# Q, K and V by Strassen's seven half-size products, with the attention of all tiles ahead of projection and FFN

## The edit

Nine of the twelve group products of Q, K and V (K of group 1, V of all groups, Q and K of groups 2 and 3) go over to Strassen's seven products (Winograd's form). The x of a group and a weight are each taken as 2x2 blocks. GpSimd makes four sums of x per group and the last two sums of each weight (128x2048), VectorE the first two sums of each weight. A "set" is seven products of one bank each, half of a group product. ScalarE copies p1 and p5 (and p6 for V) from PSUM, VectorE and GpSimd add them up in f32 to four results. All groups now use one q_fm and one k_fm. The attention outputs of all tiles are kept; projection and FFN come after, with wo in wq's memory and the sign weights in wk's, and x read again into freed memory. GpSimd does the softmax's last product; ScalarE's exp goes by head with the maximum as bias. The first four tiles' probabilities, too, are transposed by DMA, and tiles 4 to 7 of x are cast by their loading DMA.

```diff
+DUOS = [("k", 1), ("v", 0), ("v", 1), ("q", 2), ("k", 2), ("q", 3), ("k", 3), ("v", 2), ("v", 3)]
+DUO = {d: i for i, d in enumerate(DUOS)}
+STEPS = ("p1", "p6", "p2", "p7", "p5", "p4", "p3")
...
         def tensor_program(e):
+            def multiply(i, bank, x_of, w_of):
+                w, g, pair = set_of(i)
+                for m in range(1 if w == "v" else 2):
+                    for k in range(4):
+                        if w == "v":
+                            mm = e.matmul(bank[:, :], x_of(k), w_of(k), start=(k == 0), stop=(k == 3))
+                        else:
+                            at = (2 * pair + m) * 128
+                            mm = e.matmul(bank[:, m * 256:(m + 1) * 256], w_of(k)[:, at:at + 128], x_of(k),
+                                          start=(k == 0), stop=(k == 3))
+                return mm
...
+                elif name == "p6":
+                    e.wait_ge(gp_s, 4 * g + 2)
+                    e.wait_ge(dve_w[w], 2)
+                    mm = multiply(i, take(name, i), x_summed(2), w_summed(2))
...
+                elif name == "p7":
+                    e.wait_ge(gp_s, 4 * g + 3)
+                    e.wait_ge(gp_w[w], 1)
+                    mm = multiply(i, take(name, i), x_summed(3), w_summed(3))
...
+                elif name == "p4":
+                    e.wait_ge(gp_w[w], 2)
+                    mm = multiply(i, take(name, i), x_plain(1, 1), w_summed(4))
...
+            for u in range(2, 8):
+                q1(u)
+            duo("k", 1)
+            duo("v", 0)
+            group(scores, 1)
+            duo("v", 1, lambda: group(attn_out, 0))
+            duo("q", 2)
+            duo("k", 2, lambda: group(attn_out, 1))
+            duo("q", 3, lambda: group(scores, 2))
+            duo("k", 3)
+            duo("v", 2, lambda: group(scores, 3))
+            duo("v", 3, lambda: group(attn_out, 2))
+            for t in range(NT - 1):
                 out_proj(t)
                 for f in ffn_in_slot(t):
                     ffn(f)
+                if t < GT:
+                    attn_out(3 * GT + t)
...
         def vector_program(e):
+            def c12(i):
+                e.wait_ge(pe_step["p3"], i + 1)
+                e.wait_ge(gp_u4, i + 1)
+                e.tensor_tensor(place(i, 1, 0), as_placed(i, bank_of("p3", i)[:, :]), as_placed(i, u2[i % 2][:, :]),
+                                ALU.add).then_inc(dve_c12, 1)
...
         def gpsimd_program(e):
+            def s3(g):
+                e.tensor_tensor(even(x_sum(g, 3)), x_half(g, 0, 0), x_half(g, 0, 1), ALU.subtract).then_inc(gp_s, 1)
...
+            def t3(w):
+                e.wait_ge(dve_w[w], 2)
+                e.tensor_tensor(w_sum(w, 3), w_sum(w, 2), w_block(w, 0, 0), ALU.subtract).then_inc(gp_w[w], 1)
...
+            def add_set(i):
+                if set_of(i)[0] == "v":
+                    e.wait_ge(act_p1, i + 1)
+                    e.wait_ge(act_p6, V_SETS.index(i) + 1)
+                    e.tensor_tensor(u2[i % 2][:, :], u2[i % 2][:, :], p1[:, :], ALU.add).then_inc(gp_u2, 1)
+                e.wait_ge(act_p5, i + 1)
+                e.wait_ge(dve_u3, i + 1)
+                wait_for_place(e, i)
+                e.tensor_tensor(place(i, 1, 1), as_placed(i, p5[:, :]), as_placed(i, u3[i % 2][:, :]),
+                                ALU.add).then_inc(gp_c22, 1)
+                e.wait_ge(*u2_made(i))
+                e.tensor_tensor(u2[i % 2][:, :], u2[i % 2][:, :], p5[:, :], ALU.add).then_inc(gp_u4, 1)
...
+            s1(1)
+            s2(1)
+            s3(1)
+            s4(1)
+            softmax_out(0)
+            softmax_out(1)
+            t3("k")
+            softmax_out(2)
+            t4("k")
+            softmax_out(3)
+            duo("k", 1)
+            t3("v")
+            t4("v")
+            for t in range(3 * GT, NT):
+                x_stage(t)
+            duo("v", 0)
+            s1(2)
+            s2(2)
+            duo_and_softmax("v", 1, GT)
+            s3(2)
+            s4(2)
+            t3("q")
+            t4("q")
+            duo("q", 2)
+            s1(3)
+            s2(3)
+            s3(3)
+            s4(3)
             for i in range(KC):
                 wf_stage(i)
+            duo("k", 2)
+            duo_and_softmax("q", 3, 2 * GT)
+            duo("k", 3)
```

More of the change, by code:

```diff
@@ new lines, in tiles_s, with tiles_a, halves, duo @@
+    def tiles_s(g):
+        return [("S", t) for t in range(GT * g, GT * g + GT)]
+    def tiles_a(g):
+        return [("A", i) for i in range(2 * GT * g, 2 * GT * (g + 1))]
+    def halves(stage, t):
+        return [(stage, 2 * t), (stage, 2 * t + 1)]
+    def duo(w, g, tiles=()):
+        i = 2 * DUO[w, g]
+        first = [(step, i) for step in STEPS]
+        return first[:2] + list(tiles) + first[2:] + [(step, i + 1) for step in STEPS]
+    u = [("T", i) for i in range(8)] + [("QK", n) for n in range(15)]
@@ new lines, in bank_order @@
+    u += [("X", 0), ("X", 1), ("QK", 15), ("Q1", 0)] + tiles_s(0)
+    u += [("Q1", 1), ("X", 2), ("X", 3)] + [("Q1", n) for n in range(2, 8)]
+    u += duo("k", 1) + duo("v", 0) + tiles_s(1) + duo("v", 1, tiles_a(0))
+    u += duo("q", 2) + duo("k", 2, tiles_a(1)) + duo("q", 3, tiles_s(2)) + duo("k", 3)
+    u += duo("v", 2, tiles_s(3)) + duo("v", 3, tiles_a(2))
+    for t in range(NT - 1):
+        u += halves("O", t)
+        for f in ffn_in_slot(t):
+            u += halves("F", f)
+        if t < GT:
+            u += halves("A", 3 * GT + t)
@@ new lines, in build_program, with u2_read @@
+        gp_u2, gp_u4, gp_c22 = sem("gp_u2"), sem("gp_u4"), sem("gp_c22")
+        gp_w = {w: sem(f"gp_w{w}") for w in "qkv"}
+        def qk_evicted(n):
+            return (act_qk if n % 2 == 0 else dve_qk), n // 2 + 1
+        V_SETS = [i for i in range(2 * len(DUOS)) if DUOS[i // 2][0] == "v"]
+        QK_SETS = [i for i in range(2 * len(DUOS)) if DUOS[i // 2][0] != "v"]
+        def u2_read(i):
+            if i in V_SETS:
+                return act_p6, V_SETS.index(i) + 1
+            return dve_u2, QK_SETS.index(i) + 1
@@ L249, in zeros @@
                 for _ in range(n):
[L250 to L258, removed]
+                    e.matmul(bank_of("T", 7)[:, :], pT_early[:, 0:128], pT_early[:, 0:512], start=True, stop=True)
             def transpose_cast(j):
-                e.wait_ge(gp_cast, j + 1)
+                e.wait_ge(d_xs[j], 16)
                 bank = take("X", j)[:, :].bitcast(BF16)
@@ L284, in by_piece, with k0 @@
                             mm.then_inc(pe_qk, 1)
+            def k0(n):
+                m = n % 8
+                bank = take("QK", n)
+                for k in range(KC):
+                    mm = e.matmul(bank[:, :], wk[:, k * D + m * 128: k * D + (m + 1) * 128],
+                                  xfm[0][:, k * 512:(k + 1) * 512],
+                                  start=(k == 0), stop=(k == KC - 1))
+                mm.then_inc(pe_qk, 1)
             def q1(u):
@@ L314, in scores @@
             def scores(t):
                 g, j = divmod(t, GT)
[L316 to L321, removed]
-                        e.wait_ge(*qk_evicted(n))
+                if j == 0 and g == 0:
+                    for n in (6, 7, 14, 15):
+                        e.wait_ge(*qk_evicted(n))
@@ L323, in scores @@
+                if j == 0 and g == 1:
+                    e.wait_ge(act_q1, 4)
+                    e.wait_ge(dve_q1, 4)
+                if j == 0 and g >= 1:
+                    done = 2 * DUO["k", g] + 2
+                    for evicted_by in (dve_c11, gp_c22, dve_c21, dve_c12):
+                        e.wait_ge(evicted_by, done)
                 bank = take("S", t)
@@ L367, in out_proj @@
                     for k in range(KC):
-                        mm = e.matmul(bank[:, :], ao[t % 2][:, k * 128:(k + 1) * 128],
+                        mm = e.matmul(bank[:, :], ao[t][:, k * 128:(k + 1) * 128],
                                       wo[:, k * D + hf * 512: k * D + (hf + 1) * 512],
@@ L385, in ffn, with duo, group @@
                     mm.then_inc(pe_f, 1)
+            def duo(w, g, tiles=None):
+                i = 2 * DUO[w, g]
+                for name in STEPS:
+                    if tiles and name == STEPS[2]:
+                        tiles()
+                    step(name, i)
+                for name in STEPS:
+                    step(name, i + 1)
+            def group(what, g):
+                for t in range(GT * g, GT * g + GT):
+                    what(t)
             zeros(ZEROS[0])
@@ L448, in tensor_program @@
             ffn(LAST)
-        def sq1_no(t):
-            return SQUARES.index(("c", t)) + 1
         SQUARES = []
-        for t in range(NT - 2):
+        for t in range(NT - 1):
             done = ffn_in_slot(t - 1)
@@ new lines, in keep_p6, with keep_p5 @@
+            def keep_p6(i):
+                e.wait_ge(pe_step["p6"], i + 1)
+                if i >= 2:
+                    e.wait_ge(dve_c12, i - 1)
```

(244 more changed lines are left out.)

675 lines of the change are left out of this document (313 added, 362 removed).

## What the kernel has to compute

```python
q = (src @ Wq + bq).reshape(B, nb, bs, H, dk)      # B=8, S=2048, D=1024, H=8, dk=128, bs=64, nb=32
k = (src @ Wk + bk).reshape(B, nb, bs, H, dk)
v = (src @ Wv + bv).reshape(B, nb, bs, H, dk)
scores = jnp.einsum('bnqhd,bnkhd->bhnqk', q, k) * dk ** (-0.5)
probs = jax.nn.softmax(scores, axis=-1)
out = jnp.einsum('bhnqk,bnkhd->bnqhd', probs, v).reshape(B, S, D)
attn = out @ Wo + bo
x = _layernorm(x + attn)
x = _layernorm(x + jnp.einsum('bsi,oi->bso', x, jnp.sign(weight)))
```

## Baseline

| what | before |
|---|---|
| time, median of 3 runs | 318.83 us (318.47 to 320.31) |
| the profiled execution's own time | 318.82 us |
| its span on the slowest core | 317.1 us (cores 314.9 to 317.1) |
| granted TensorE clock, cores | 0.993 to 0.998 of full |
| TensorE matmul busy | 302.8 us (95%) |
| VectorE / ScalarE / GpSimd busy | 143.5 / 156.7 / 76.5 us |
| share of TensorE in the chain that ended last | 91% |

### Profiler output for the unedited kernel

How to read it: one execution, slowest core, us unless ns; L and a number is a source line. 1 busy time by engine, 2 the same in 40 slices (tenths; PEclk the granted TensorE clock), 3 DMA queues, 4 the chain that set the end, 5 groups by cost and what they waited for, 6 DMA issues and landing times.

```text
span 317.1 us, 5914 instructions; the slowest of 8 cores (314.9 to 317.1 us)
## 1 busy us (share of the span) xinstructions
PE 302.8 (95%) x1962; PEld 148.5 (47%) x1962; DVE 143.5 (45%) x336; ACT 156.7 (49%) x256; POOL 76.5 (24%) x87
## 2 busy tenths in 40 slices
PE   4789999999999999999999999999999999999991
PEld 1634458844444444444444444444444444444441
DVE  0412047547345772321415543153415665754655
ACT  0403044223684454455445745537346728765595
POOL 2990052299110002002001311121111214312000
PEclk9999999999999999999999999999999999999998
DMA  6999999999999945204735432320323343435135
GB/s 168 200 163 176 249 214 157 186 171 171 152 167 206 155 97 129 52 2 102 181 69 149 68 132 52 132 51 16 120 50 89 95 134 92 117 101 172 37 100 198
DMA packets 51980, 40.23 MB, mean 127 GB/s; under 512 B 41432, under 2 KB 41456, under 8 KB 51952
## 3 DMA queue, kind: packets, MB, share of 16 engines
q0 software_dynamic: 10432, 26.22, 38.5%
q1 hardware_dynamic: 41376, 13.39, 22.3%
q10 hardware_dynamic: 144, 0.26, 0.2%
HBM read 34.09 MB, written 8.39 MB: 134 GB/s over the span
## 4 chain that ended last, share of the span: by engine, by line
PE 91%; DMA 5%; DVE 1%; issue 1%; ACT 1%; POOL 0%; DVEq 0%; ACTq 0%; SPq 0%; POOLq 0%
PE pb L309 23%; PE pb L340 18%; PE pb L368 18%; PE pb L382 17%; PE pb L280 7%; PE pb L295 4%; DMA wq_sb<-wq 4%; PE pb L328 2%; PE pb L355 2%; DMA row<-x 2%; DVE row L770 1%; PE pb L264 0%; POOL wq_sb L929 0%; PE pb L256 0%; DVE bns L774 0%
## 5 line engine op out<-in xcount | busy, mean ns | idle before, releaser
L340 PE MATMUL pb<-wv_sb,xfm 128*128 128x512 bf16 x256 | 58.0, 380 | 0.0
L368 PE MATMUL pb<-wo_sb,ao 128*128 128x512 bf16 x256 | 57.9, 379 | 0.0
L382 PE MATMUL pb<-swt_sb,cT 128*128 128x512 bf16 (+2 forms) x264 | 57.4, 373 | 0.0
L965 POOL TENSOR_TENSOR row<-row,bo_bc 128x1024 f32<-128x1024 f32 x16 | 38.3, 2408 | 54.8 <-DVE pn L707 47.0
L309 PE MATMUL pb<-xfm,wk_sb 128*128 128x512 bf16 x208 | 46.9, 379 | 0.0
L735 DVE SCALAR_TENSOR_TENSOR row<-pb,row 128x512 f32<-128x512 f32 x32 | 22.1, 691 | 49.7 <-PE pb L368 49.4
L526 ACT ACTIVATE r1c<-row,nm 128x1024 bf16<-128x1024 f32 x16 | 18.4, 1149 | 43.6 <-DVE nm L742 43.6
L382 PEld LDWEIGHTS pb<-swt_sb,cT 128*128 128x128 bf16 x264 | 25.5, 98 | 29.8
L969 POOL DMA_DIRECT2D y<-row x13 | 7.3, 562 | 132.9 <-ACT row L548 132.9
L368 PEld LDWEIGHTS pb<-wo_sb,ao 128*128 128x128 bf16 x256 | 24.7, 98 | 29.2
L340 PEld LDWEIGHTS pb<-wv_sb,xfm 128*128 128x128 bf16 x256 | 23.8, 98 | 27.3
(11 more groups left out here) (75 smaller groups left out, 277.5 us busy)
## 6 DMA issues: line engine op xcount, KB each, us to landing
y<-row POOLq DMA_DIRECT2D x13, 512.0 KB, 3.0
row<-x POOLq DMA_DIRECT2D x12, 512.0 KB, 5.4
row<-x SPq DMA_DIRECT2D x4, 512.0 KB, 7.3
wq_sb<-wq POOLq DMA_DIRECT2D x8, 256.0 KB, 13.2
wk_sb<-wk POOLq DMA_DIRECT2D x8, 256.0 KB, 21.2
wv_sb<-wv POOLq DMA_DIRECT2D x1, 2048.0 KB, 41.1
wo_sb<-wo POOLq DMA_DIRECT2D x1, 2048.0 KB, 54.6
stg<-x POOLq DMA_DIRECT2D x8, 256.0 KB, 6.0
```

What stands on the lines that cost most here:

```text
L340: mm = e.matmul(bank[:, :], xfm[g % 2][:, k * 512 + j * 128: k * 512 + (j + 1) * 128], wv[:, k * D + hf * 512: k * D + (hf + 1) * 512], st ...
L368: mm = e.matmul(bank[:, :], ao[t % 2][:, k * 128:(k + 1) * 128], wo[:, k * D + hf * 512: k * D + (hf + 1) * 512], start=(k == 0), stop=(k ...
L382: mm = e.matmul(bank[:, 0:wide], cT[t % NCT][:, k * 128:(k + 1) * 128], swt[:, k * D + at: k * D + at + wide], start=(k == 0), stop=(k == ...
L965: e.tensor_tensor(row[t % NR][:, :], row[t % NR][:, :], bo_bc[:, :], ALU.add).then_inc(gp_bias, 1)
```

## Timing with the edit

The kernel now needs 16.3% more time.

| what | before | after |
|---|---|---|
| time, median | 318.76 us (318.47 to 320.31, 4 runs) | 370.91 us (370.17 to 371.77, 4 runs) |
| ratio after to before, 95% interval | | 1.1625 [1.1579, 1.1672] |
| span of the slowest core | 317.1 us | 369.7 us |
| granted TensorE clock, cores | 0.993 to 0.998 | 0.905 to 0.927 |
| TensorE / VectorE / ScalarE / GpSimd busy | 302.8 / 143.5 / 156.7 / 76.5 us | 306.7 / 189.4 / 174.6 / 210.3 us |

A forecast was written before the change was run, and what follows sets the result against it. The prediction took TensorE to bound the kernel where the change acts. From 318.8 us it took off 17 us of TensorE work and added 33 us of waits for GpSimd: 335 us, with overlap 333 us, range 312 to 343.

The forecast's parts named there:

- TensorE's saving: Nine group products of Q, K and V lose one matmul in eight, 16 us; with transposes of probabilities 1.5 us, 17 us less.
- a two-input add on GpSimd costs the same in bf16 as in f32: GpSimd's sums and adds: 2.4 us per 1024 elements, a weight sum 4.8 us, a softmax product 1.2 us.
- The four waits for GpSimd in the sum: TensorE waits 9 us in K of group 1, 6 in V of group 0, 14 in Q and 4 in K of group 2.
- VectorE's five adds of 0.69 us fit a set of 6.4 us: Result adds of each set of seven products: VectorE's five, 0.69 us each, fit in the set's 6.4 us.
- a little less: Over the whole kernel, waits that overlap bring the time a little under the summed 335 us.
- the last stage stays bound by TensorE: In the last stage TensorE still sets the time; no size was given.
- The way to the other side: GpSimd's bf16 adds run near 1.0 us per 1024, some 10 us of waits are left, near 312 us; faster had chance 0.25.

## Looking back

### Why the prediction was wrong

The forecast was 333 us (range 312 to 343); the kernel took 370.91. The direction and its reason, that TensorE waits for GpSimd, held; the size, +14 us against +52 us, did not. The sum of 335 us fell short by 36 us, and two things make up nearly all of it: some 18 us of waits for results and banks, and 19 us of slow matmuls, neither of which stood in the sum.

- The main cause: the sums and adds that seven-product multiplication needs were put on GpSimd, in one queue, and TensorE waits for them. Leaving out the sums of x and of the weights took the kernel from 370.9 to 327.8 us, leaving out GpSimd's adds of results alone to 343.3 us, leaving out both to 314.9 us. So these sums and adds are worth 56 us; either cut alone wins 14.7 us of that, in part because sums stand behind adds in the queue. VectorE's six weight sums were left out together with GpSimd's and are in the 56 us; their share was not measured by itself. Counted from the 320.1 us that the kernel before took beside these runs, the change is +2.4 us for the new order of stages, -7.5 us for the fewer matmuls and +56 us for the sums and adds.
- TensorE's saving: 16 us for one matmul in eight less in nine group products (and 1.5 us for transposes of probabilities, not tested by itself). The saved work is real, but it was worth less than half of that. With the new order of stages and plain products the kernel took 322.5 us, with the seven products and no work of GpSimd for them 314.9 us: 7.5 us. In that pair TensorE's busy time from K of group 1 to the projection fell by 14.0 us (135.6 to 121.6) and its idle time rose by 7.3 us (4.5 to 11.8).
- That a two-input add on GpSimd costs the same in bf16 as in f32: held. 1024 elements took 2.1 us, up to 3.1 beside a sum on VectorE (predicted 2.4, as in f32), a weight sum of 2048 4.05 us, once 5.0 (4.8), a softmax product 1.0 us, up to 2.0 beside such a sum (1.2). The Trainium skill, GPSIMD Engine Reference, section 3.1, puts a two-input add of 2048 f32 elements at 4497 ns and lays its pace to the read port that both inputs take in turn; this trace's 4.05 us in bf16 agrees with the figure to a tenth, and no run here shows the port.
- The four waits for GpSimd in the sum: predicted 9 (K of group 1), 6 (V of group 0), 14 (Q of group 2) and 4 us (up to Q of group 3). The trace has 6.2 + 2.4 = 8.6, 3.7 + 0.4 = 4.1, 7.7 + 4.5 + 0.7 = 12.9 and 3.4 + 1.9 = 5.3: 31 us against 33. This step held in size. Its account of Q of group 2 lacked VectorE: 7.7 of the 12.9 us ended with VectorE's second sum of Q's weight, done at 134.8 us behind V's adds. GpSimd's sum for p7 was done only at 142.9 us, so an earlier sum on VectorE would not by itself have brought p7 forward.
- The first step that failed: "VectorE's five adds of 0.69 us fit a set of 6.4 us" (a set is seven products, half of a group product). They fit as a load, but the last result of a group product of V passes from ScalarE to GpSimd, VectorE, GpSimd, VectorE, and the result of V of group 2 was in place 9.2 us after its last product (226.8 to 236.0 us), with attention tiles waiting for it. The first 3.5 of the 9.2 us went by before GpSimd's first add began, as ScalarE came late to a copy behind the softmax. Such waits for results and banks, in V of groups 1, 2 and 3 and K of group 3, make up most of the other 18 us of the 49.2 us that TensorE was idle. With GpSimd's adds alone left out, waits of this kind still came to about 9 us, so those adds account for about half.
- The second: the sum had no term for TensorE's clock, and took it that overlap makes the waits "a little less". The granted clock was 1.00 before K of group 1 and 0.84 from there to the projection; after the 6.2 us wait in K of group 1 products took 1.7 us instead of 0.87, until about 80 us. The same matmuls kept TensorE busy 140.5 us in the changed kernel and 121.6 us with the sums and GpSimd's adds left out. That 19 us is a part of the 56 us, and not one to be had by itself: with 178 spare matmuls put in the waits the clock rose to 0.965 or more on every core, and the time fell by only 2.7 us. TensorE's own work was done some 17 us faster, but the time that it stood idle or ran spare matmuls grew from 49.2 to 62.4 us, since a faster TensorE reaches the next sum earlier and waits longer for it.
- That the last stage stays bound by TensorE: held. From the first projection matmul to the end the changed kernel took 119.8 us, with TensorE busy for 111.7 of them, and the new order of stages with plain products took 119.0 us for the same part; as a whole it costs 2.4 us over the kernel before.
- The way to the other side, bf16 adds on GpSimd near the 1.0 us per 1024 elements of a cast and a time near 312 us, failed at its condition: the adds took 2.1 us.

What stays open: the price of the sums on another engine, or made earlier in GpSimd's queue, was not tried; nor was leaving out the sums of x alone or VectorE's weight sums alone. What of the 11.8 us of idle that are left without any of these sums and adds could be taken away is open too.

### What to carry to other kernels

Fewer matmuls pay only if the helper engines deliver the last operand and the last result in time: lay out the helper's queue in order, with the start of each item, and look at what stands just ahead of the item that TensorE needs, not at the helper's load (here 127.8 us busy in 189.7). Count for every end of a stage the whole chain of hand-overs between engines behind the last product, not their sum per set. And price a wait of several us on TensorE twice, once as idle and once as slow work behind it, but do not expect the second part back from keeping the clock up while the helper still sets the pace (here 2.7 us of 19).

### What the runs showed of the hardware

A two-input add in SBUF on VectorE and one on GpSimd slow each other. VectorE of the changed kernel, the first two sums of V's weight, both of 2048 elements:

```profile
69.67 1.34 DVE L839 TENSOR_TENSOR wv_sb<-wv_sb 128x2048 bf16<-128x2048 bf16 x1
71.12 4.88 DVE L844 TENSOR_TENSOR tv<-wv_sb 128x2048 bf16<-128x2048 bf16 x1
```

GpSimd was in the last sum of K's weight from 69.89 to 74.92 us, 5.03 us instead of 4.05. That fits a port held by one of the two at a time: VectorE's first sum came first and took 1.34 us (1.22 and 1.37 in the other two weights), GpSimd's sum lost about 1 us to it, and VectorE's second sum, which started at 71.12, took 4.88 us and ended 1.1 us after GpSimd's. VectorE's second sums of the other two weights, which started during an instruction of GpSimd, likewise ended 1.1 us after it and took 2.36 and 1.88 us. The sums of x on GpSimd likewise took 2.9 to 3.1 us next to such a sum on VectorE and 2.1 us alone. The Trainium skill, Advanced Engine Details and Errata, GPSIMD Details, says that GpSimd shares a read and a write interface with VectorE and conflicts with instructions there that have two SBUF inputs; these durations agree.
